# A second expert mixture that reads the MLP's output transposed and unnormalised, and a first mixture with its weights' loads and its stand-in products rearranged

## The edit

In the MLP the down product is formed transposed (features on partitions), in banks 5 and 7, one for each half of the features, on top of the residual, which four products with the identity put there. The second mixture copies these banks without subtracting the mean; instead the mean over the features is taken out of Wa and of the router's weights (`centre`, means formed on TensorE in the first mixture and kept by ScalarE). Row statistics are taken from rows that TensorE turns back (`turn_rows`), and the copy of the rows in `x1` is what the experts are added to. GpSimd's splits work on half the columns at a time. In the first mixture Wb is loaded by SyncE's queue behind Wa, the stand-in products go from 14 to 9 ahead of it and from 18 to 4 behind it.

```diff
+    g.x12 = g.Y[0][:].rearrange("p (t k) n -> p t (k n)", t=TT_)
+    g.mean_of = g.outer[1]
+    g.wa_mean = [x[:].rearrange("p t d -> p (t d)") for x in (g.x, g.xn)]
...
+    g.h2 = g.QS[:].rearrange("p (t k) n -> p t (k n)", t=TT_)
...
-def first_down_load(act, g, S, d):
+def first_down_load(sp, g, S, d):
     for e in range(0, NE, 2):
-        act.dma_start(g.wb[:, e:e + 2], d["Wb"][e:e + 2].rearrange("e r d -> r e d")
-                      ).then_inc(S(f"first_down_in{e}"), 16)
+        sp.dma_start(g.wb[:, e:e + 2], d["Wb"][e:e + 2].rearrange("e r d -> r e d")
+                     ).then_inc(S(f"first_down_in{e}"), 16)
...
+X2T_BANKS = (5, 7)
+ROWS_BANK = 0
+MEAN_BANKS = (2, 3)
...
+
+
+def norm_vector(nc, dve, g, S, n, x):
+    stats_vector(nc, dve, g, S, n, x, "f", g.f_stats, g.f_mv)
+    dve.wait_ge(S("f_mv"), n + 1)
+    if n == 0:
+        for t in range(TT_):
+            nc.vector.tensor_scalar(g.xn[:, t, :], x[:, t, :], g.f_mv[:, t, 0:1], None, ALU.subtract
+                                    ).then_inc(S("xn"), 1)
+    else:
+        best_vector(nc, dve, g, S, n)
+
+    dve.wait_ge(S("rstd"), n + 1)
+    nc.vector.tensor_tensor(g.q1[:], g.f_mv[:, :, 1], g.rstd[:], ALU.mult).then_inc(*g.v.next())
     g.v.wait(dve)
+    nc.vector.tensor_tensor(g.q2[:], g.q1[:], g.rstd[:], ALU.mult).then_inc(*g.v.next())
+    g.v.wait(dve)
+    nc.vector.tensor_scalar(g.q3[:], g.q2[:], float(D), 1e-24, ALU.mult, ALU.max).then_inc(S("q3"), 1)
+
+
+def router_vector(nc, dve, g, S, n):
+    if n == 0:
+        best_vector(nc, dve, g, S, n)
+    g.v.wait(dve)
+    nc.vector.tensor_tensor(g.diff[:], g.logits[:], g.top[:, :, 0:1].to_broadcast([P, TT_, NE]), ALU.subtract
+                            ).then_inc(*g.v.next())
+    names_vector(nc, dve, g, S)
+    g.v.wait(dve)
+    dve.wait_ge(S("rn"), n + 1)
+    nc.vector.tensor_tensor(g.rnr[:], g.rn[:], g.rstd[:], ALU.mult).then_inc(*g.v.next())
+    g.v.wait(dve)
+    nc.vector.tensor_tensor(g.diff2[:], g.diff[:], spread(g.rnr[:, :], [P, TT_, NE]), ALU.mult
+                            ).then_inc(S("diff2"), 1)
...
 def second_vector(nc, dve, g, S):
-    norm_vector(nc, dve, g, S, 1, g.x2)
-    dve.wait_ge(S("xn_hi"), 2)
-    nc.vector.tensor_tensor(g.xn_parts[1], g.bank[0][:].rearrange("p (k t) -> p k t", k=KT),
-                            g.xn_parts[0].bitcast(F32), ALU.subtract).then_inc(S("xn_lo"), 1)
-    nc.vector.tensor_copy(g.xnT[:], g.bank[0][:].rearrange("p (k t) -> p k t", k=KT)).then_inc(S("xnT"), 1)
+    for k in range(KT):
+        dve.wait_ge(S("xn_hi"), 2 + k)
+        raw = g.bank[X2T_BANKS[k]][:, 0:T]
+        nc.vector.tensor_tensor(g.xn_parts[1][:, k, :], raw, g.xn_parts[0][:, k, :].bitcast(F32), ALU.subtract
+                                ).then_inc(S("xn_lo"), 1)
+        nc.vector.tensor_copy(g.xnT[:, k, :], raw).then_inc(S("xnT"), 1)
+    dve.wait_ge(S("xT"), KT + 1)
+    norm_vector(nc, dve, g, S, 1, by_tile(g.bank[ROWS_BANK]))
     router_vector(nc, dve, g, S, 1)
     for e in range(NE):
-        weigh(nc, dve, g, S, 1, e, g.x2, g.x1)
+        weigh(nc, dve, g, S, 1, e, g.x1, g.x1)
...
 def second_scalar(nc, act, g, S):
-    norm_scalar(nc, act, g, S, 1)
-    act.wait_ge(S("xT"), KT + 1)
-    nc.scalar.activation(g.xn_parts[0].rearrange("p k t -> p (k t)"), g.bank[0][:], ACT.Copy).then_inc(S("xn_hi"), 1)
-    length_scalar(nc, act, g, S, 1)
+    for k in range(KT):
+        act.wait_ge(S("mdown"), NM // 2 + k)
+        nc.scalar.activation(g.xn_parts[0][:, k, :], g.bank[X2T_BANKS[k]][:, 0:T], ACT.Copy).then_inc(S("xn_hi"), 1)
 
     def hidden(p):
 
         act.wait_ge(S("up"), PAIRS + p + 1)
-        wait(act, S("hc_lo"), p - 1)
+        wait(act, S("hc_lo"), 2 * (p - 1))
         nc.scalar.activation(g.hc[p % 2][:], g.bank[2 + p % 2][:], ACT.Copy)
         nc.scalar.activation(g.hidden[p][0], g.bank[2 + p % 2][:], ACT.Copy).then_inc(S("hc"), 1)
 
     hidden(0)
+    norm_scalar(nc, act, g, S, 1)
+    length_scalar(nc, act, g, S, 1)
+    nc.scalar.activation(g.x1[:], by_tile(g.bank[ROWS_BANK]), ACT.Copy)
+    hidden(1)
     router_scalar(nc, act, g, S, 1)
-    for p in range(1, PAIRS):
+    for p in range(2, PAIRS):
         hidden(p)
...
+    pe.wait_ge(S("blank"), 1)
+    for part in range(2):
+        for k in range(KT):
+            last = nc.tensor.matmul(g.bank[MEAN_BANKS[part]][:], g.mean_of[:],
+                                    g.wa[:, k, part * NE // 2:(part + 1) * NE // 2, :].rearrange("p e r -> p (e r)"),
+                                    start=(k == 0), stop=(k == KT - 1))
+        if part == 0:
+            for k in range(KT):
+                last = nc.tensor.matmul(g.bank[1][:, 0:NE], g.mean_of[:], g.router[:, k, :], start=(k == 0),
+                                        stop=(k == KT - 1))
+        last.then_inc(S("wa_mean"), 1)
+
 
 def second_tensor(nc, pe, g, S):
-    pe.wait_ge(S("xn"), 2 * TT_)
-    for k in range(KT):
-        for t in range(TT_):
-            last = nc.tensor.transpose(g.bank[0][:, k * T + t * P:k * T + (t + 1) * P], g.xn[:, t, k * P:(k + 1) * P],
-                                       g.ident[:])
-    last.then_inc(S("xT"), 1)
-    warm(nc, g, 7)
+    def first_up():
+        pe.wait_ge(S("experts_split"), 4)
+        parts = [(a, b, k, i) for b in range(2) for k in range(KT) for a in range(2 - b) for i in range(2)]
+        for n, (a, b, k, i) in enumerate(parts):
+            if (a, i) == (0, 0):
+                pe.wait_ge(S("xn_lo" if b else "xn_hi"), 1 + k + (1 - b))
+            last = nc.tensor.matmul(g.bank[2][:, i * T:(i + 1) * T], g.wa_parts[a][:, k, i, :], g.xn_parts[b][:, k, :],
+                                    start=(n == 0), stop=(n >= len(parts) - 2), skip_group_check=True)
+        last.then_inc(S("up"), 1)
 
     def up(p):
-        if p == 0:
-            pe.wait_ge(S("xn_hi"), 2)
-        pe.wait_ge(S("experts_split"), 2 * p + 1)
+        pe.wait_ge(S("experts_split"), 4 * p + 4)
         wait(pe, S("hc"), PAIRS + p - 1)
         for i in range(2):
             last = three_products(nc, g.bank[2 + p % 2][:, i * T:(i + 1) * T],
                                   lambda part, k: g.wa_parts[part][:, k, 2 * p + i, :],
-                                  lambda part, k: g.xn_parts[part][:, k, :], KT,
-                                  right_low=(S("xn_lo"), 1) if p == i == 0 else None)
+                                  lambda part, k: g.xn_parts[part][:, k, :], KT)
         last.then_inc(S("up"), 1)
 
+    def turn_rows():
+        for k in range(KT):
+            pe.wait_ge(S("xnT"), 2 + k)
+            for t in range(TT_):
+                last = nc.tensor.transpose(g.bank[ROWS_BANK][:, t * D + k * P:t * D + (k + 1) * P],
+                                           g.xnT[:, k, t * P:(t + 1) * P], g.ident[:])
+        last.then_inc(S("xT"), 1)
+
     def down(p):
-        pe.wait_ge(S("experts_split"), 2 * p + 2)
+        pe.wait_ge(S("experts_split"), 4 * p + 2)
         pe.wait_ge(S("hc"), PAIRS + p + 1)
-        pe.wait_ge(S("hc_lo"), p + 1)
         for i in range(2):
             e = 2 * p + i
+            pe.wait_ge(S("hc_lo"), e + 1)
             wait(pe, S("weighed"), (NE + max(e - DOWN_BANKS[1] + 1, 0)) * TT_)
             for t in range(TT_):
                 last = three_products(nc, down_bank(g, 1, e)[:, t * D:(t + 1) * D],
@@ -590,8 +634,8 @@
                                       lambda part, k: g.wb_parts[part][:, e, :], 1)
             last.then_inc(S("down"), 1)
 
-    up(0)
-    pe.wait_ge(S("xnT"), 2)
+    first_up()
+    turn_rows()
     router_tensor(nc, pe, g, S)
     up(1)
...
 def second_pool(nc, pool, g, S):
     for p in range(PAIRS):
-        for second in range(2):
+        for second in (1, 0):
             w, parts = expert_parts(g, p, second)
-            pool.wait_ge(S(f"experts_in{2 * p}"), 16 * (KT + KT + 1))
-            nc.gpsimd.tensor_copy(parts[0], w).then_inc(*g.p.next())
-            g.p.wait(pool)
-            nc.gpsimd.tensor_tensor(parts[1], w, parts[0].bitcast(F32), ALU.subtract).then_inc(S("experts_split"), 1)
+            if second:
+                pool.wait_ge(S(f"experts_in{2 * p}"), 16 * (KT + KT + 1))
+            else:
+                pool.wait_ge(S("centred"), p + 1)
+            for i in range(2):
+                nc.gpsimd.tensor_copy(parts[0][:, i], w[:, i]).then_inc(*g.p.next())
+                g.p.wait(pool)
+                nc.gpsimd.tensor_tensor(parts[1][:, i], w[:, i], parts[0][:, i].bitcast(F32), ALU.subtract
+                                        ).then_inc(S("experts_split"), 1)
     for p in range(PAIRS):
         pool.wait_ge(S("hc"), PAIRS + p + 1)
-        nc.gpsimd.tensor_tensor(g.hidden[p][1], g.hc[p % 2][:], g.hidden[p][0].bitcast(F32), ALU.subtract
-                                ).then_inc(S("hc_lo"), 1)
+        for i in range(2):
+            part = slice(i * T, (i + 1) * T)
+            nc.gpsimd.tensor_tensor(g.hidden[p][1][:, part], g.hc[p % 2][:, part], g.hidden[p][0][:, part].bitcast(F32),
```

(89 more changed lines are left out.)

## The computation

```python
def _layernorm(x, axis=-1, eps=1e-05):
    m = jnp.mean(x, axis=axis, keepdims=True)
    v = jnp.var(x, axis=axis, keepdims=True)
    return (x - m) / jnp.sqrt(v + eps)

def _L0_ffn_ref(hidden_states, router_w, Wa, Wb):      # 8 experts, rank 128, top 2
    x = hidden_states.reshape(-1, D)
    norm = jnp.maximum(jnp.linalg.norm(x, axis=-1, keepdims=True), 1e-12)
    router_logits = x / norm @ router_w
    routing_weights = jax.nn.softmax(router_logits.astype(jnp.float32), axis=-1)
    rw, selected_experts = jax.lax.top_k(routing_weights, TOP_K)
    rw = rw / jnp.sum(rw, axis=-1, keepdims=True)
    combine = jnp.sum(jax.nn.one_hot(selected_experts, N_EXPERTS, dtype=rw.dtype) * rw[..., None], axis=1)
    out = jnp.zeros((x.shape[0], OUT_F), dtype=hidden_states.dtype)
    for e in range(N_EXPERTS):
        out = out + combine[:, e, None] * (x @ Wa[e] @ Wb[e])
    return out.reshape(B, S, OUT_F)

x = x + 0.5 * _L0_ffn_ref(_layernorm(x), router_w, Wa, Wb)     # first mixture
x = x + _L0_attn_ref(_layernorm(x), ...)   # gated delta rule on 16 heads, then
                                           # h2 = _rmsnorm(x, ln2_w); x + silu(h2 @ w_gate) * (h2 @ w_up) @ w_down
x = x + 0.5 * _L0_ffn_ref(_layernorm(x), router_w, Wa, Wb)     # second mixture
```

## Baseline

| | |
|---|---|
| time, median of 3 (lowest, highest) | 243.34 us (243.25, 261.84) |
| profiled execution's own time; its span, slowest core | 243.86 us; 242.0 us |
| spans of the 8 cores; their granted TensorE clocks | 239.8 to 242.0 us; 0.993 to 1.000 |
| busy share: TensorE, VectorE, ScalarE, GpSimd | 94%, 70%, 57%, 56% |
| chain that ended last, by engine: PE, GpSimd, VectorE | 30%, 22%, 8% |

### Profiler output for the unedited kernel

How to read it: one execution, slowest core, us unless ns; L and a number is a source line. 1 busy time by engine, 2 the same in 40 slices (tenths; PEclk the granted TensorE clock), 3 DMA queues, 4 the chain that set the end, 5 groups by cost and what they waited for, 6 DMA issues and landing times.

```text
span 242.0 us, 5585 instructions; the slowest of 8 cores (239.8 to 242.0 us)
## 1 busy us (share of the span) xinstructions
PE 227.3 (94%) x1859; PEld 202.2 (84%) x1859; DVE 169.9 (70%) x475; ACT 138.5 (57%) x496; POOL 136.4 (56%) x315
## 2 busy tenths in 40 slices
PE   6999999998999979999998997999999999999992
PEld 6888995697888868988787896999888789999991
DVE  4347529259999979999793784787796674534693
ACT  2220236699889689889844467468666453342340
POOL 3500268600122888778878778749978609980260
PEclk9999999999999999999999999999999999999998
DMA  4928964003229531044142392652211148000001
GB/s 133 285 46 220 329 143 133 1 1 89 74 57 219 149 81 45 5 68 89 29 91 41 87 303 36 159 137 42 55 45 46 43 120 226 4 0 3 0 3 46
DMA packets 39613, 22.28 MB, mean 92 GB/s; under 512 B 20960, under 2 KB 38560, under 8 KB 39584
## 3 DMA queue, kind: packets, MB, share of 16 engines
q1 hardware_dynamic: 38080, 20.73, 34.2%
q10 hardware_dynamic: 1504, 1.19, 1.6%
HBM read 20.60 MB, written 1.31 MB: 91 GB/s over the span
## 4 chain that ended last, share of the span: by engine, by line
PE 30%; POOL 22%; DVE 8%; issue 7%; DMA 6%; SPq 2%; ACT 1%; DVEq 0%; POOLq 0%; ACTq 0%
POOL Yb L1179 11%; PE bank L104 10%; POOL outer L1176 10%; PE bank L699 3%; PE bank L1417 2%; DMA Lb<-l_dram 2%; DVE x L418 2%; PE bank L1445 2%; DMA l_dram<-Lt 2%; POOL conv L1753 2%; PE bank L1073 1%; DMA flat<-y_dram 1%; DMA y_dram<-Yb 1%; PE bank L1425 1%; DVE res L1208 1%
## 5 line engine op out<-in xcount | busy, mean ns | idle before, releaser
L905 DVE SCALAR_TENSOR_TENSOR conv<-bank,conv_taps,conv 128x254 f32<-128x254 f32 (+2 forms) x128 | 54.9, 474 | 9.2 <-ACT conv L982 7.3
L1073 PE MATMUL bank<-hT,projections_or_mlp 128*128 128x256 f32 x192 | 45.4, 380 | 0.0
L1073 PEld LDWEIGHTS bank<-hT,projections_or_mlp 128*128 128x128 f32 x192 | 35.3, 190 | 4.4 <-issue 0.2
L1179 POOL TENSOR_TENSOR Yb<-Yb,outer 128x60 f32<-128x60 f32 (+24 forms) x104 | 30.9, 297 | 8.2
L699 PE MATMUL bank<-ident 128*128 128x128 f32 x226 | 30.7, 287 | 2.2 <-POOL ident L1725 2.0
L1176 POOL TENSOR_TENSOR outer<-Lb,Yb 128x60 f32<-128x60 f32 (+24 forms) x82 | 23.6, 288 | 13.4 <-DMA Lb<-l_dram 6.9
L699 PEld LDWEIGHTS bank<-ident 128*128 128x128 f32 x226 | 28.5, 201 | 2.8 <-POOL ident L1725 2.0
L982 ACT ACTIVATE conv<-bank,conv_taps 128x256 f32<-128x256 f32 x48 | 20.6, 495 | 10.3 <-PE bank L1073 10.3
L1753 POOL TENSOR_TENSOR conv<-conv,hc 128x512 f32<-128x512 f32 x6 | 7.6, 1274 | 21.4 <-DVE conv L905 21.4
L418 DVE SCALAR_TENSOR_TENSOR x<-bank,comb,x 128x256 f32<-128x256 f32 x32 | 13.1, 476 | 4.5 <-PE bank L543 4.4
L1208 DVE SCALAR_TENSOR_TENSOR res<-bank,u_fo,res 128x256 f32<-128x256 f32 x32 | 13.9, 477 | 3.1 <-PE bank L104 2.6
(11 more groups left out here) (264 smaller groups left out, 628.9 us busy)
## 6 DMA issues: line engine op xcount, KB each, us to landing
experts_or_gates<-in_Wa_dram SPq DMA_DIRECT2D x16, 128.0 KB, 4.9
projections_or_mlp<-in_wq_dram SPq DMA_DIRECT2D x8, 256.0 KB, 4.1
projections_or_mlp<-in_wk_dram SPq DMA_DIRECT2D x8, 256.0 KB, 4.3
projections_or_mlp<-in_wv_dram SPq DMA_DIRECT2D x8, 256.0 KB, 4.9
wo<-in_wo_dram SPq DMA_DIRECT2D x8, 256.0 KB, 2.9
Lb<-l_dram SPq DMA_DIRECT2D x12, 128.0 KB, 2.7
experts_or_gates<-in_Wb_dram ACTq DMA_DIRECT2D x4, 256.0 KB, 7.8
wgb<-in_wgb_dram SPq DMA_DIRECT2D x8, 128.0 KB, 6.1
```

Of the source, the lines that this page charges most:

```text
L905: last = nc.vector.scalar_tensor_tensor(out=out, in0=g.bank[c][:, at:at + T - s], scalar=g.taps[:, c * TAPS + TAPS - 1 - s, u * PER + hh:u ...
L1073: last = nc.tensor.matmul(g.bank[c][:, hh * T:(hh + 1) * T], g.wqkv[:, u % WSLOTS, c, k, hh * DH:(hh + 1) * DH], g.hT[:, k, :], start=(k = ...
L1179: ops.tensor_tensor(Y[:, 0:width, j + 1:], Y[:, 0:width, j + 1:], terms, ALU.subtract).then_inc(*own.next())
```

## Forecast, written ahead of the run

The prediction took a serial chain at the kernel's end to set the time: 243.3 - 4.5 (experts start sooner) + 0.8 (turning at the front later) = 239.6 us, range 237.6 to 241.8.

## On the chip

Run time went down by 1.5%.

| | before | after |
|---|---|---|
| time, median (lowest, highest) | 243.56 us (243.25, 261.84) | 240.47 us (239.08, 241.35), 4 runs |
| ratio to the kernel before, 95% interval | | 0.9854 [0.9809, 0.9899] |
| profiled execution: its time; span of the slowest core; mean of the 8 spans | 243.86; 242.0; 241.0 us | 240.12; 238.4; 236.9 us |
| turning ahead of the gates begins, mean of the 8 cores | 28.14 us | 27.59 us |
| MLP's first VectorE step (rows times `rms2`), mean | 197.53 us | 197.42 us |

What follows compares the result with a forecast made beforehand.

Steps and rivals of the forecast that it cites:

- 4.5 us gained at the end: Behind the MLP: a shorter serial chain lets the experts start near 227.4 instead of 231.86, 4.5 us sooner.
- 0.8 us lost at the front: First mixture: about 5.0 us of products replace 4.18 us of stand-ins, so the turning at 27.73 comes 0.8 us later.
- The forecast of the logits: Behind the MLP's last product: logits can be read about 3 us after it instead of 7.6.
- The MLP's end: End of the MLP: may come 0.4 us sooner, since the last down product starts before its remainder is there.
- The term that was mis-sized: Logits to experts: statistics, about 1.7 us with the length's steps, join the path; name steps stop waiting for ScalarE.
- these steps no longer wait for ScalarE: Router, behind the logits: the name steps no longer wait for ScalarE; no separate size given.
- The addition of experts: End of the kernel: its length, 6.36 us, stays unchanged and it still ends last.
- The shorter warm-up: Start of the kernel: fewer leading stand-ins could give 1 us.
- The step that failed: Front: the load for the taps queues behind four weight loads, about 1 to 2 us later, eating the warm-up's gain.
- The other half of that term: Behind the first down products: means and four stand-ins, about 5.0 us, replace 4.18 us; turning 0.8 us later.
- The strongest counter-case: MLP and router: Wa's centring waits for expert loads, GpSimd collides with router steps, 2 us each; time 243.6 us.

Runs made afterwards that it cites:

- the second mixture alone: Changed kernel with the first mixture's loads and 14 leading stand-ins put back, means kept: span 238.42 ± 0.26 us, 3.0 ± 0.3 under the kernel before.
- the first mixture's part alone: Kernel before with down weights on SyncE's queue behind the up weights and 9 leading stand-ins instead of 14: 240.31 ± 0.41 us, 0.4 ± 0.5 under before.

## Review

### Why the prediction was right, and which of its terms were not

The forecast was 239.6 us in a range of 237.6 to 241.8; the time is 240.47 us (ratio 0.9854 to the kernel before). It came from two terms, 4.5 us gained at the end and 0.8 us lost at the front. The first was right in its mechanism and 0.5 us too large, the second had the wrong sign. That the time came within 0.9 us of the forecast is partly luck: the loss of 0.8 us at the front that did not come more than made up for the 0.5 us missing at the end, so that the mean of the 8 cores fell by 4.1 us where 3.7 were forecast, and the scatter of the cores, which no term of the forecast held, then left 3.1 us of it to the slowest core, which is the metric.

**The main cause of the gain is the shorter row of dependent steps behind the MLP.** The down product comes out transposed with the residual in it, so TensorE starts on the experts without the addition in rows, the mean, its subtraction and the turning: the first expert product begins at 218.48, before the MLP's last product has ended (218.62), where it began 5.1 us behind it in the kernel before. From the MLP's first VectorE step to the addition of experts it takes 29.16 us instead of 33.13 (means of 8 cores), 4.0 us less. The traces divide it so:

| means of the 8 cores, us | before | after | gained |
|---|---|---|---|
| MLP's first VectorE step to the end of its last product | 20.49 | 19.97 | 0.5 |
| from there to the first expert product | 5.10 | -0.14 | 5.2 |
| from there to the reading of the logits | 2.50 | 3.38 | -0.9 |
| from there to the addition of experts | 5.04 | 5.95 | -0.9 |

Two things of this were isolated by runs. With only the stand-in products (products that nothing reads) in this stretch made fewer, until they hardly held anything up, the kernel before gained 1.0 us in the trace; so a quarter of the 4.0 us is TensorE no longer working through stand-ins while its data are ready, and the other 3.0 us are not to be had that way. With the new second mixture but the first mixture's loads and leading stand-ins as they were, the kernel was still 3.0 ± 0.3 us faster than before, with a turning ahead of the gates 1.0 us later than before, and 4.1 us shorter from the MLP's first step to the experts. The third row grew because the turning back of the rows now stands ahead of the router's products. How the 3.0 us divide among the steps that were taken out is read from the rows; no run takes them out one by one.

**The forecast of the logits** was right: about 3 us behind the last product, measured 3.2 instead of 7.6. **The MLP's end** was to come 0.4 us sooner; from the MLP's first VectorE step to its last product the slowest core took 19.53 us instead of 20.03, so 0.5.

**The term that was mis-sized is the way from the logits to the experts.** The forecast had the experts start 4.5 us sooner, with the logits 3 us behind the last product, so about 5.5 us for this way; behind the MLP's first step they start 4.0 us sooner, and the way takes 6.2 us on the slowest core and 5.95 as a mean, instead of 5.0 before. What made it longer is seen in the rows. The last steps of the statistics and the lengths stand there now, three steps of 0.2 us from one to the next when nothing holds them. And VectorE waits 0.59 us for ScalarE's exponential (0.28 us on one core), for which it did not wait before: then the steps that name the chosen experts ran while the exponential was formed, now they run ahead of it. The forecast counted as a gain that these steps no longer wait for ScalarE; it left out that the exponential loses its cover. Of the 0.59 us, 0.34 lie between the end of the step that the exponential needs and its start (0.03 before), while ScalarE copies a pair of hidden values. No run changed this order, so these sizes come from the rows alone.

GpSimd's subtraction of the hidden values' remainders did not make the way longer, but it did not get cheaper either, as its smaller pieces might suggest. In the kernel before it held two steps for a full-width piece each (`diff` 1.21 us and `comb` 1.18 us instead of 0.17, together 2.05 us, on every core). In the changed kernel the pieces are half as long: on the slowest core they hold four steps (0.66, 0.67, 0.71 and 0.68 us, together 2.05 us again), on six cores three (1.5 us together) and on one core seven, beside its splits of Wa as well (2.9 us), 1.8 us as a mean. With the remainders cut to 2 of every 256 columns, the four steps took 0.16 to 0.18 us and the experts came 1.6 us sooner (means of the 8 cores), of which 1.1 ± 0.3 us reached the end. Such a step is held until the piece ends: two pieces of 0.72 us ran from 222.44, the first to about 223.16, and `q`, begun at 222.53, ended at 223.19. The step `total`, a reduction of one operand, took 0.17 us in the middle of GpSimd's work. The Trainium skill, page "SBUF — State Buffer", section "Who interferes with whom", states that a VectorE instruction with two SBUF inputs contends with a GpSimd instruction that reads SBUF and that a reduction never does on this chip; the trace agrees on both counts (0.66, 0.71 and 0.68 us, and 0.17 us). Two inputs are not needed for it, though: the step that took 0.67 us is a TENSOR_SCALAR with one.

**The addition of experts** was to keep its length: 6.53 us instead of 6.36.

**The front's loss of 0.8 us did not come; the turning ahead of the gates was 0.55 us earlier (27.59 against 28.14, means).** The shorter warm-up gave what was forecast and more: its instructions took 4.12 us instead of 5.40 (means of the 8 cores), 1.3 us less, and the products on the convolution taps came 1.3 us sooner (18.94 against 20.24). The step that failed is that the load for the convolution taps would come 1 to 2 us later and eat what the shorter warm-up gives. That load landed 1.0 us sooner (18.2 against 19.1, means). Four loads of Wb stand ahead of it on SyncE's queue now, but the eight loads of Wa there take 3.98 to 4.00 us instead of 5.18 to 8.08. Two other runs show that this goes with ScalarE's queue: with Wb put back on it (and 14 leading stand-ins) the eight loads took 5.20 to 7.09 us in the changed kernel, and with Wb moved to SyncE's queue (and 9 stand-ins) 3.98 to 4.01 us in the kernel before. Only two cores waited for the load (0.86 and 1.54 us). The other half of that term was right: from the taps to the turning it takes 8.65 us instead of 7.90, 0.75 us more for the means of the expert weights, forecast 0.8.

**What the means cost is not isolated.** With the products and copies that form them left out, the turning came at 25.87 us and the kernel was 6.3 ± 0.3 us under before, where the change in full, on another chip, was 3.9 ± 0.3 us under: 2.4 ± 0.4 us, against 1.1 that I had expected. But that run also has 12 stand-ins where the changed kernel has 4, and from the taps to the turning it took 7.04 us instead of 8.65. In the changed kernel the first tile of rows lies ready for 1.00 us before TensorE turns it, and the last four stand-ins before that take 1.05 us; in the kernel before it lies ready for 0.92 us behind 18 stand-ins; in that run for 0.06 us. So about 0.9 us of the 1.6 us (0.7 us by the turning's end, which then has to wait for the second tile) is TensorE's time and may be open to fewer stand-ins as well, in either kernel. The other 0.7 us is ScalarE's copy of the means, which stands ahead of the variance's logarithm (a wait of 0.70 us, 0.03 without it). This is read from the rows; a run with the means and without the four stand-ins was not made, nor one of the kernel before with fewer than 18. Between the run without the means and the second mixture alone, the front differed by 3.3 us and the spans by 3.3 ± 0.4, which shows that a shift of the front is passed on.

**The strongest counter-case** was that VectorE's centring of Wa would wait for loads inside the MLP and GpSimd's pieces would collide with the router, 2 us each. The first did not happen: the MLP became 0.5 us shorter with the centring in it. The second is real in kind, but it was already there before: 2.05 us then, 1.8 us as a mean now.

What stays open: whether the 0.5 us by which the turning came sooner was of use at the end. Between it and the MLP the mean advantage shrank from 0.55 to 0.11 us, with cores scattered over 2.7 us before and 3.8 us after at that point, and the run of the first mixture's part alone (0.4 ± 0.5 us) can't tell; the clock of that run's front was lower, 0.92 instead of 1.00.

### What to carry to other kernels

If a normalisation stands between two products, ask whether the second can take the unnormalised, transposed output of the first: the mean can be taken out of the weights, the scale applied at the very end, and the statistics then run beside the product instead of ahead of it. Work taken off a serial tail has to be paid for where it is put, and the front was no free place here: with the means formed there, the way from the convolution taps to the turning became 0.75 us longer, and leaving them out, with 12 stand-ins in place of 4, made the kernel 2.4 ± 0.4 us faster. When a step is put ahead of another that feeds a second engine, ask what that engine's answer was hidden behind: here an exponential that cost nothing before cost 0.59 us. Halving a competitor's instruction does not halve what it costs when more of one's own short steps then run into it: 2.05 us became 1.8.

### What the runs showed of the hardware

A VectorE step on 128x2 numbers took 0.66 us beside a GpSimd subtraction and 0.16 us without it; it ended within 0.03 us of the end of GpSimd's piece. The issue of eight loads on SyncE's queue took 5.18 to 8.08 us on the 8 cores while ScalarE's queue issued four at its start, and 3.98 to 4.00 us when those four followed on SyncE's queue. The same 28 instructions of stand-ins at the start took 4.85 to 6.03 us on the 8 cores of the kernel before, and 18 of them 3.71 to 4.21 us.
